# Attention scores from two groups of 64 array rows instead of 128, in four PSUM banks instead of three

**Profile.** One profiled execution on the slowest core, in us unless ns is written; L12 is line 12 of the kernel. 1 busy time (PEld: TensorE's weight loads), 2 busy tenths in 40 slices (PEclk: granted clock), 3 DMA queues, 4 the chain that ended last, 5 costly groups with the idle time before them and its releaser, 6 DMA issues. The chain is left out here.

```text
span 1027.8 us, 18656 instructions
## 1 busy us (share of the span) xinstructions
PE 959.5 (93%) x6532; PEld 869.0 (85%) x6532; DVE 833.3 (81%) x2049; ACT 497.2 (48%) x1061; POOL 467.1 (45%) x663
## 2 busy tenths in 40 slices
PE   6999999999589999998899999999958999999997
PEld 4999999999478888887799999999946888888885
DVE  4799999998499999986777777777667898898874
ACT  3454433333198888886444433333234444444442
POOL 1235454452266666664211211211026777777762
PEclk9899999999799999999999999999978999999999
DMA  9020000000000000000100000000000000000000
GB/s 343 17 93 2 2 2 1 1 2 2 0 1 1 1 1 1 1 1 3 48 1 2 1 2 1 2 1 1 2 1 0 21 2 22 21 22 21 22 21 21
DMA packets 6076, 18.21 MB, mean 18 GB/s; under 512 B 864, under 2 KB 2784, under 8 KB 5472
## 3 DMA queue, kind: packets, MB, share of 16 engines
q1 hardware_dynamic: 5264, 16.52, 4.2%
q10 hardware_dynamic: 720, 0.50, 0.2%
HBM read 12.83 MB, written 4.19 MB: 17 GB/s over the span
## 5 line engine op out<-in xcount | busy, mean ns | idle before, releaser
L668 ACT COPY a_xTs<-a_psQ 128x256 f32<-128x256 f32 x64 | 23.9, 373 | 260.5 <-PE a_psQ L740 260.5
L732 PE MATMUL a_psS<-kblk,a_qTs 128*128 128x308 f32 (+2 forms) x768 | 148.2, 339 | 1.4 <-DVE a_qTs L561 1.4
L805 PEld LDWEIGHTS a_psO<-vblk,a_prob 128*128 128x128 f32 x1280 | 149.0, 192 | 0.0
L805 PE MATMUL a_psO<-vblk,a_prob 128*128 128x51 f32 (+1 forms) x1280 | 148.9, 272 | 0.0
L1398 PE MATMUL f_psGU<-wgu,f_xTs 128*128 128x512 f32 (+1 forms) x576 | 141.7, 391 | 3.8 <-ACT f_silu L1350 2.4
L499 DVE TENSOR_REDUCE a_mx<-a_psS 128x6 f32<-128x462 f32 (+1 forms) x192 | 111.6, 582 | 21.3 <-PE a_psS L732 14.3
L732 PEld LDWEIGHTS a_psS<-kblk,a_qTs 128*128 128x128 f32 x768 | 119.3, 193 | 5.4 <-DVE a_qTs L561 1.6
L1398 PEld LDWEIGHTS f_psGU<-wgu,f_xTs 128*128 128x128 f32 x576 | 103.9, 192 | 19.7 <-DVE f_xTs L1162 4.4
L636 POOL TENSOR_TENSOR a_rstd<-a_mv,expo 128x1 f32<-128x1 f32 x64 | 15.3, 239 | 222.6 <-DVE a_mv L573 222.6
L1024 PEld LDWEIGHTS s_psY<-w,s_hid 128*128 128x128 f32 x768 | 97.6, 188 | 17.9 <-POOL s_hid L942 14.1
L1024 PE MATMUL s_psY<-w,s_hid 128*128 128x256 f32 x768 | 102.5, 282 | 6.5 <-POOL s_hid L942 6.5
(11 more groups left out here) (155 smaller groups left out, 1911.3 us busy)
## 6 DMA issues: line engine op xcount, KB each, us to landing
out_x<-x SPq DMA_DIRECT2D x8, 512.0 KB, 2.6
x<-in_x SPq DMA_DIRECT2D x3, 1024.0 KB, 13.7
w<-in_w SPq DMA_DIRECT2D x1, 2304.0 KB, 9.1
w<-in_w SPq DMA_DIRECT2D x2, 1024.0 KB, 18.4
a_mask<-in_mask SPq DMA_DIRECT2D x4, 308.0 KB, 3.9
wat<-in_att SPq DMA_DIRECT2D x1, 1024.0 KB, 21.1
x<-in_x SPq DMA_DIRECT2D x1, 768.0 KB, 9.7
wat<-in_att SPq DMA_DIRECT2D x2, 256.0 KB, 5.4
```

What stands on the lines that cost most here:

```text
L732: mm = nc.tensor.matmul(psS[n][:, (a - h0) * KV:(b - h0) * KV], qTs[:, u, p, k, :], kblk[:, r, t // R, k, (a - 8 * k) * KV:(b - 8 * k) * K ...
L805: mm = nc.tensor.matmul(psO[:, CH[c] * VW:(CH[c] + n) * VW], prob[:, v, c * P:(c + 1) * P], vblk[:, t // R, c * NJ * VW:(c * NJ + n) * VW] ...
```

**Timings so far.**

| | us |
|---|---|
| time, median of 3 runs | 1027.33 (1027.13 to 1029.32) |
| the profiled execution's own time | 1029.57 |
| its span in the trace | 1027.8 |
| TensorE matmul busy, share of the span | 959.5 (93%) |
| TensorE weight loads busy | 869.0 (85%) |
| VectorE busy | 833.3 (81%) |
| ScalarE busy | 497.2 (48%) |
| GpSimd busy | 467.1 (45%) |
| granted TensorE clock, mean | 0.978 of full |

**Task.**

```python
# layer 1 (queries from x); layer 2 is the same with W_kv, W_q, W_o and a mask
q = (layernorm(x) @ Wq + bq)          # 4 x 1024 x 256, as 16 heads of 16
k = (ctx @ Wk + bk); v = (ctx @ Wv + bv)   # 4 x 77 x 256
scores = einsum('bhqd,bhkd->bhqk', q, k) / sqrt(16)   # 16 heads x 77 keys
# layer 2: scores = where(mask == 0, -1e20, scores)
attn = softmax(scores)
x = x + einsum('bhqk,bhkd->bhqd', attn, v).merged() @ Wo + bo
```

**Change tried.** Each chunk's scores are computed by two matmuls of 64 array rows each instead of by matmuls of 128 rows: rows 0 to 63 hold four heads, rows 64 to 127 the other four. Each of the four groups of four heads has its own PSUM bank with 308 columns. Matmuls of the two row groups alternate, and each names its place in the array. Per tile there are 12 score matmuls of 308 columns (before: 12 of 154 to 462), in the second attention with 4 mask matmuls of 308 columns ahead of them (before: 3). The scores of a tile now wait for all subtractions of the tile before at once.

The block layout of the keys holds four heads instead of eight, so a batch's keys are built by 4 copies (before: 8) of unchanged shape, with a mask of two 16-row blocks; VectorE builds the first batch, ScalarE the others.

VectorE has four row maxima and four subtractions of 4 heads a tile (before: three of each, of 6, 6 and 4 heads), and its low part of the output transposes (`oT_low`) stands behind the fourth row maximum (before: the third).

Only one bank is left for transposed probabilities, so each of the three groups of transposes waits for the exponential of the group before it (before: of the one before that). The output projection moves ahead of the last of these groups. The value transposes at the start of a layer go round three banks instead of four.

The diff, cut to these parts:

```diff
            if CH[c] < 8 * h + 8 and CH[c] + NJ > 8 * h]
-DVE_KEYS = 5
 NF1 = -(-FF1 // P)
-SCORE_BANKS = [(0, 6), (6, 12), (12, 16)]
+ROWS = 64
+NR = P // ROWS
+NB = KC * NR
+BH = ROWS // HD
 EXP_GROUPS = [(0, 4), (4, 8), (8, 10)]
...
                 pe.wait_ge(self.bias_done, 1)
-            if n >= 4:
-                pe.wait_ge(self.vblk_done, n - 3)
+            if n >= 3:
+                pe.wait_ge(self.vblk_done, n - 2)
             off = (c * P) % KV
             for b in range(B):
-                mm = self.nc.tensor.transpose(self.psV[n % 4][:, b * P:(b + 1) * P], self.vT[:, h, b, off:off + P],
+                mm = self.nc.tensor.transpose(self.psV[n % 3][:, b * P:(b + 1) * P], self.vT[:, h, b, off:off + P],
                                               self.g["ident"][:])
...
         return (self.g[f"kblk{self.l}"][:, :, b, :, n * KV:(n + 1) * KV],
-                self.kTs[:, :, :, b * KV:(b + 1) * KV].bitcast(F32), self.g["headmask"][:, n:n + 1])
-
-    def first_keys_on_scalar(self, act):
-
-        act.wait_ge(self.k_low, KC)
-        for n in range(DVE_KEYS, 8):
-            dst, src, mask = self.head_block(0, n)
-            self.nc.scalar.activation(dst, src, ACT.Copy, scale=mask).then_inc(self.first_keys, 1)
+                self.kTs[:, :, :, b * KV:(b + 1) * KV].bitcast(F32), self.g["groupmask"][:, n:n + 1])
 
...
         dve.wait_ge(self.k_low, KC)
-        for n in range(DVE_KEYS):
+        for n in range(BH):
             dst, src, mask = self.head_block(0, n)
...
 
-    def later_keys(self, act, n):
-
-        dst, src, mask = self.head_block(1 + n // 8, n % 8)
-        self.nc.scalar.activation(dst, src, ACT.Copy, scale=mask).then_inc(self.more_keys, 1)
+    def later_keys(self, act, b):
+
+        if b == 1:
+            act.wait_ge(self.k_low, KC)
+            act.wait_ge(self.g["groupmask_set"], 1)
+        for n in range(BH):
+            dst, src, mask = self.head_block(b, n)
+            self.nc.scalar.activation(dst, src, ACT.Copy, scale=mask).then_inc(self.more_keys, 1)
 
...
                 vb[:, :, i0:i0 + width, 0:HD],
-                self.psV[n % 4][:].rearrange("p (b n) -> p b n", b=B)[:, :, col:col + width * HD]
+                self.psV[n % 3][:].rearrange("p (b n) -> p b n", b=B)[:, :, col:col + width * HD]
                 .rearrange("p b (n w) -> p b n w", w=HD),
...
 
-        psS = [ps(f"psS{n}", [P, 512]) for n in range(3)]
-        psT = [ps(f"psT{n}", [P, 512]) for n in range(2)]
+        psS = [ps(f"psS{n}", [P, 512]) for n in range(NB)]
+        psT = ps("psT", [P, 512])
         psO = ps("psO", [P, 512])
...
 
-        context = Context(nc, sem, g, l, ctx, psS[0:2], psT, (psO, psY, *psT))
+        context = Context(nc, sem, g, l, ctx, psS[0:2], (psT, psO), (psO, psY, psT))
         inputs = Inputs(nc, sem, g, ctx) if l == 0 else None
-        KEY_STEPS = 12
 
...
 
-                def row_max(t, u, n):
-                    h0, h1 = SCORE_BANKS[n]
-                    wait(dve, score_mm, 3 * t + n + 1)
-                    nc.vector.tensor_reduce(mx[:, u, h0:h1],
-                                            psS[n][:, 0:(h1 - h0) * KV].rearrange("p (h k) -> p h k", k=KV),
+                def row_max(t, u, j):
+                    wait(dve, score_mm, NB * t + j + 1)
+                    nc.vector.tensor_reduce(mx[:, u, j * BH:(j + 1) * BH],
+                                            psS[j][:, 0:BH * KV].rearrange("p (h k) -> p h k", k=KV),
                                             AX.X, ALU.max).then_inc(mx_set, 1)
 
-                def shift(t, u, n):
-                    h0, h1 = SCORE_BANKS[n]
-                    wait(dve, mx_set, 3 * t + n + 1)
-                    if n == 0:
+                def shift(t, u, j):
+                    wait(dve, mx_set, NB * t + j + 1)
+                    if j == 0:
                         wait(dve, prob_mm, 3 * (t - 1))
                     nc.vector.tensor_tensor(
-                        shifted[:, u, h0 * KV:h1 * KV].rearrange("p (h k) -> p h k", k=KV),
-                        psS[n][:, 0:(h1 - h0) * KV].rearrange("p (h k) -> p h k", k=KV),
-                        mx[:, u, h0:h1].unsqueeze(2).broadcast_to([P, h1 - h0, KV]),
+                        shifted[:, u, j * BH * KV:(j + 1) * BH * KV].rearrange("p (h k) -> p h k", k=KV),
+                        psS[j][:, 0:BH * KV].rearrange("p (h k) -> p h k", k=KV),
+                        mx[:, u, j * BH:(j + 1) * BH].unsqueeze(2).broadcast_to([P, BH, KV]),
                         ALU.subtract).then_inc(shifted_ready, 1)
...
                         row_max(i, u, 2)
+                        shift(i, u, 1)
+                        row_max(i, u, 3)
                     if valid(i - 2):
...
                     if valid(i):
-                        shift(i, u, 1)
                         shift(i, u, 2)
+                        shift(i, u, 3)
                     if piece_of(i) is not None:
...
                 if inputs:
-                    dve.wait_ge(inputs.in_const, 16 * 4)
+                    inputs.group_mask(dve)
+                    dve.wait_ge(g["groupmask_set"], 1)
                 context.first_keys_on_vector(dve)
...
                                 wait(act, pv_mm, t - 1)
-                            nc.scalar.activation(prob[:, v, c0 * P:c1 * P], psT[(3 * v + n) % 2][:, 0:(c1 - c0) * P],
+                            nc.scalar.activation(prob[:, v, c0 * P:c1 * P], psT[:, 0:(c1 - c0) * P],
                                                  ACT.Exp, scale=scale).then_inc(prob_ready, 1)
...
                             wait(act, q_mm, t + 1)
-                            wait(act, score_mm, 3 * (t - 1))
+                            wait(act, score_mm, NB * (t - 1))
                             for k in range(KC):
...
                 context.key_copies(act)
-                context.first_keys_on_scalar(act)
                 for i in range(FIRST, 0):
...
                         context.projection_high(act)
-                    if i < KEY_STEPS:
-                        context.later_keys(act, 2 * i)
-                        context.later_keys(act, 2 * i + 1)
+                    if 0 < i < B:
+                        context.later_keys(act, i)
 
...
                     if t == 0:
-                        pe.wait_ge(context.first_keys, 8)
+                        pe.wait_ge(context.first_keys, BH)
                     elif t % R == 0:
-                        pe.wait_ge(context.more_keys, 8 * (t // R))
+                        pe.wait_ge(context.more_keys, BH * (t // R))
                     if l and t % R == 0:
                         pe.wait_ge(mb_set, t // R + 1)
-                    for n, (h0, h1) in enumerate(SCORE_BANKS):
-                        wait(pe, shifted_ready, 3 * (t - 1) + n + 1)
-                        if l:
-                            nc.tensor.matmul(psS[n][:, 0:(h1 - h0) * KV].rearrange("p (h k) -> p h k", k=KV), identb[:],
-                                             mb[:, t * KV:(t + 1) * KV].unsqueeze(1).broadcast_to([P, h1 - h0, KV]),
+                    wait(pe, shifted_ready, NB * t)
+                    if l:
+                        for j in range(NB):
+                            nc.tensor.matmul(psS[j][:, 0:BH * KV].rearrange("p (h k) -> p h k", k=KV), identb[:],
+                                             mb[:, t * KV:(t + 1) * KV].unsqueeze(1).broadcast_to([P, BH, KV]),
                                              start=True, stop=False, skip_group_check=True)
-                        for k in range(KC):
-                            a, b = max(h0, 8 * k), min(h1, 8 * k + 8)
-                            if a < b:
-
-                                for m, (p, r) in enumerate(((1, 0), (0, 1), (0, 0))):
-                                    mm = nc.tensor.matmul(psS[n][:, (a - h0) * KV:(b - h0) * KV], qTs[:, u, p, k, :],
-                                                          kblk[:, r, t // R, k, (a - 8 * k) * KV:(b - 8 * k) * KV],
-                                                          start=(l == 0 and m == 0), stop=(m == 2),
-                                                          skip_group_check=True)
-                        mm.then_inc(score_mm, 1)
+                    for c in range(KC):
+                        for m, (p, r) in enumerate(((1, 0), (0, 1), (0, 0))):
+                            for q in range(NR):
+                                part = slice(q * ROWS, (q + 1) * ROWS)
+                                mm = nc.tensor.matmul(psS[NR * c + q][:, 0:BH * KV], qTs[part, u, p, c, :],
+                                                      kblk[part, r, t // R, c, :], start=(l == 0 and m == 0),
+                                                      stop=(m == 2), skip_group_check=True,
+                                                      tile_position=(q * ROWS, 0))
+                                if m == 2:
+                                    mm.then_inc(score_mm, 1)
 
...
```

(37 more changed lines are left out.)

**Predicted.** TensorE, busy without a gap, bounds the kernel before; afterwards a loop through VectorE and TensorE sets the step. Savings of 5 us and 13 us in the two attentions sum to 18 us less: 1010 us, range 995 to 1029.

**After the run.** Change in run time: -0.2%.

The changed kernel takes 1025.86 us (median of 20 runs, 1022.09 to 1030.37), the kernel before 1028.40 us (20 runs beside them, 1024.74 to 1031.08). The ratio is 0.998, with a 95% interval of 0.997 to 0.9989. The profiled execution took 1026.22 us, with a span of 1024.4 us and a mean granted clock of 0.965 (before: 0.978). The forecast was 1010 us.

What follows compares the result with a forecast made beforehand.

Steps and rivals of the forecast that it cites:

- Two row groups run side by side: Score matmuls of each tile: 12 take about 1.9 us; halved rows side by side, partly limited by weight loads, save 0.6 to 1.0.
- A loop through VectorE and TensorE then sets the step: Both attentions' steps: first 6.8 us, 0.15 saved on 32 tiles (5 us); second 7.2 to 7.3 against 7.7 (13 us).
- the maximum held back by the mask matmuls: Second attention: mask matmuls hold the first row maximum back by 0.4 us, making the step 7.2 to 7.3 us.
- a loop of 6.8 us: First attention: VectorE part 3.45, projection 0.80, two transposes 0.2, values 2.3 with latency; about VectorE's own 6.75 us.
- The 7.0: First attention's tile time before the change, in us, from 20 row maxima of the last heads in 140 us.
- The single bank of transposed probabilities costs little: Both attentions: little cost, no size given, as the exponential falls behind the queries and the projection.

**Why the time fell by 0.2% and not by the forecast 1.7%.**

The forecast was 18 us less, from 1027.3 to 1010 us; measured were 1025.9 against 1028.4. The full steps of the two attentions saved 15.8 us, close to that. But the two tails, from the scores of the last tile to the last projection, gave 9.1 us back, since the one bank left for transposed probabilities makes TensorE wait there and its granted clock falls from 1.00 to 0.50. Another 3.3 us went in starts and feed-forward layers, which no run explains.

**Two row groups run side by side: right.** The forecast was 0.6 to 1.0 us less for the 12 score matmuls of a tile. They went from 1.90 to 1.03 us. With 12 matmuls of the same size all in one row group (the operands of the other left out) they took 1.87 us and the kernel 1073 us, so the overlap of the groups is the whole of it. The Trainium skill, "TensorE: Matmul & The Clock Gate", section "Why this matters for your kernels", says that a single matmul of 32 rows takes as long as one of 128, and that the gain comes from matmuls in distinct row groups running at the same time. For 64 rows this case agrees: 1.87 us in one group, 1.90 with 128 rows, 1.03 in two groups.

**A loop through VectorE and TensorE then sets the step: right in the second attention, not in the first.** The loop runs from VectorE's reciprocal over its low part of the output transposes to TensorE's projection, last transposes and values, and back to the next reciprocal. For the second attention the forecast was a step of 7.2 to 7.3 us, 0.4 less than before; it went from 7.74 to 7.37. The waits of the changed kernel there (520 to 720 us: total, times, longest) show both turns of the loop, and the maximum held back by the mask matmuls:

```profile
DVE a_rden L494 <- PE a_psO L813: 26.5, 27, 1.0
...
DVE a_mx L503 <- PE a_psS L735: 12.0, 27, 0.5
...
PEld a_psY L761 <- DVE a_oTs L542: 5.9, 27, 0.2
```

VectorE's first row maximum waits 0.44 us a tile for the scores behind the mask matmuls, and TensorE's projection 0.22 us for VectorE.

For the first attention the forecast was a loop of 6.8 us from a step of 7.0, so 0.15 saved; the step went from 7.25 to 7.08. The saving is right, both levels are about 0.25 us too low, and that the two misses cancel is luck. The 7.0 came from counting 20 row maxima in 140 us; two starts of the score matmuls (149.97 and 157.23 us) give 7.26. And the loop is not what sets the 7.08. In the step shown the values end at 154.27 us and the reciprocal starts at 154.59, so the loop has 0.32 us to spare and would close in about 6.8, as forecast. Two of VectorE's groups of instructions between 100 and 240 us, with count, busy time, mean ns and what they waited for:

```profile
L494 DVE RECIPROCAL a_rden<-a_psO 128x16 f32<-128x16 f32 x20 | 5.0, 251 | 1.5 <-PE a_psO L813 1.5
...
L408 DVE TENSOR_SCALAR w4pow<-w4val 128x192 int32<-128x192 int32 x19 | 4.9, 260 | 4.5 <-POOL w4val L400 4.5
```

Of the 20 reciprocals only one waits for TensorE's values, for 1.5 us. What fills the step is VectorE's own work, 38.13 of 40 us or 6.75 us a step, and a wait of 0.24 us for GpSimd in the preparation of the FP4 weights, two instructions ahead of the reciprocal. This is read from the trace; no run tested it.

So of the 0.87 us that TensorE saves on scores only 0.17 and 0.37 us a step come through, as the forecast had it. Over tiles 4 to 31 and 2 to 31 that makes 15.8 us.

**"The single bank of transposed probabilities costs little": the step that failed.** The reason given was that the exponential falls behind the queries and the projection. That is so in a full step of the changed kernel. In the last two steps of each attention that transpose probabilities there are no queries any more, and in the second of them the projection doesn't stand between the groups either, so each group of transposes waits for the exponential ahead of it, 0.69 us three times in the first tail (before: 0.25 us twice). Behind the first two of these waits the granted clock goes from 1.00 to 0.50 at 254 us (2.4 to 1.2 GHz), and the tail's matmuls take about twice their time. The forecast's sum had no term for the tails and none for the clock. The stretch from the scores of the last tile to the last projection grew from 14.9 to 20.0 us in the first attention and from 15.2 to 19.2 us in the second: 9.1 us of the 15.8 are lost there.

**What shows that this is the cause.** With a second bank for the last two tiles alone, everything else as changed, both tails took 15.0 us, the clock stayed at 1.00 until the last projection, and the kernel took 1018.8 us instead of 1025.9. With the single bank kept and idle time of the tails filled with matmuls whose result nobody reads, the clock stayed at 1.00 too, the tails took 16.9 us and the kernel 1021.3 us. So of the 5.1 us that the first tail grew, at least the 3.1 between 20.0 and 16.9 are the clock. Of the 1.9 between 16.9 and 15.0 the starts of the matmuls put 1.35 down to the waits of the single bank, and the rest to the extra matmuls, which makes an estimate of 3.7 us for the clock and 1.4 for the waits. With the single bank put into the kernel before, with scores by 128 rows, its first tail took 19.9 us: the shorter score matmuls aren't needed for it.

**Nor does the reason carry to a kernel without the row groups.** With the single bank alone the steps went from 7.25 to 7.53 and from 7.74 to 8.02 us and the kernel to 1059.7 us: the projection's 0.80 us is too short to cover an exponential that starts 0.36 us behind it and takes 0.60, with its latency. In the changed kernel this loss isn't seen in a full step, since TensorE waits just ahead of the projection for VectorE, and the exponential runs meanwhile.

**What stays open.** The starts of the attentions: tiles 0 to 4 of the first took 2.1 us longer (38.2, before 36.1), with a wait of 1.70 us for an exponential on the single bank at 31.7 us in place of one of 1.26 us, and the clock at 0.50 from about 33 to 43 us (before 36 to 43). But the same stretch took 36.8 and 39.5 us in kernels that differ only in the tails, and tile 0 began anywhere from 16.8 to 19.3 us, so single profiles don't settle it. From the last projection to the end the profile has 1.7 us more (277.2 and 275.5 us), which no run took apart. With the tails mended the kernel is still 9 us above the forecast. In its profile the steps saved 14.5 us of the 18, and the starts and feed-forward layers together took 5.2 us longer than before; the largest part, 2.6 us, lies between the first attention's last projection and the second's first scores.

**What to carry to other kernels.**

When a change takes a buffer away and the new wait is hidden by other work, ask which steps don't have that work: the first and last steps of a pipeline are where the wait comes out, and where TensorE is least busy already. Read the granted clock of those stretches beside the waits, since three waits of 0.7 us cost here more through the clock (an estimated 3.7 us in the first tail) than by themselves (1.4). A saving that comes out right says little if the step before it was misread: check the level of the step, and not only the difference. And a bank that is idle in the last steps (here that of the queries) can stand in for the one that was given up.

**What the runs showed of the hardware.**

- Two row groups of 64 overlap whether their matmuls alternate or come three and three: 1.03 and 1.04 us for 12 matmuls of 308 columns, 1.87 us when all are in one group. The Trainium skill, "TensorE: Matmul & The Clock Gate", Part 3, says that a weight load passes ahead of running matmuls when it is for another row group; the 1.87 us for one group and 1.03 for two fit that, but no run here shows the loads passing by themselves.
- The granted clock fell with no gap of TensorE over 0.7 us in the 6 us ahead: between 248 and 254 us the waits were 0.69, 0.26 and 0.69 us. In the kernel before it stayed at 1.00 through two stretches of 4 us with 2.77 and 2.61 us busy, and with a second bank in the last tiles through a wait of 1.17 us at 250.9 us. So neither one wait nor the idle time of a tail says when it falls.
- Matmuls whose results nobody reads, put in front of the waits of the tails, made the kernel 4.6 us faster (1021.3 instead of 1025.9), with the clock at 1.00 through both tails.
